# Gather phase of layer 0: ten split places of eighteen instead of eight, in runs of two, with the rows rounded further ahead

**Profiler page.** How to read it: one execution, slowest core, us unless ns; L and a number is a source line. 1 busy time by engine, 2 the same in 40 slices (tenths; PEclk the granted TensorE clock), 3 DMA queues, 4 the chain that set the end, 5 groups by cost and what they waited for, 6 DMA issues and landing times. The chain is left out here.

```text
span 2544.8 us, 42637 instructions
## 1 busy us (share of the span) xinstructions
PE 2282.8 (90%) x9657; PEld 1482.6 (58%) x9658; DVE 1356.8 (53%) x2153; ACT 953.6 (37%) x1664; POOL 1554.2 (61%) x1729
## 2 busy tenths in 40 slices
PE   4999999999999999799996399999999999999974
PEld 2666666666666666688885255554454444545454
DVE  5555555555555555533337555554555545555457
ACT  2455555555555555555546311111111111111135
POOL 6777777777777775000002477777777777777723
PEclk9999999999999999899996699999999999999986
DMA  8788788887888876333316777777777777777758
GB/s 265 236 244 251 235 258 247 240 255 234 253 250 242 258 235 207 105 97 97 96 49 218 249 208 220 223 214 222 215 223 223 214 223 216 222 221 217 224 158 305
DMA packets 180571, 545.11 MB, mean 214 GB/s; under 512 B 48787, under 2 KB 51178, under 8 KB 175794
## 3 DMA queue, kind: packets, MB, share of 16 engines
q0 software_dynamic: 125120, 410.09, 55.0%
q1 hardware_dynamic: 33880, 78.23, 10.0%
q10 hardware_dynamic: 21544, 56.48, 6.7%
HBM read 493.06 MB, written 51.62 MB: 214 GB/s over the span
## 5 line engine op out<-in xcount | busy, mean ns | idle before, releaser
L796 PE MATMUL psum<-ring,select 128*125 x2600 | 1248.5, 600 | 49.3 <-SPq L531 41.1
L563 POOL DMA_INDIRECT ring<-x_d,staged x782 | 756.6, 968 | 251.8 <-issue 223.4
L563 POOL DMA_INDIRECT ring<-x_in,staged x782 | 742.5, 950 | 254.4 <-issue 225.9
L796 PEld LDWEIGHTS psum<-ring,select 128*125 128x125 f32 x2600 | 465.5, 187 | 432.9 <-issue 388.1
L894 ACT ACTIVATE rows_hi<-ring 128x512 fp32r x500 | 312.1, 625 | 583.0 <-SPq L531 478.2
L662 DVE TENSOR_TENSOR rows_lo<-ring,psum 128x512 fp32r<-128x512 f32 x400 | 269.3, 684 | 273.8 <-ACT psum L896 272.6
L829 PE MATMUL psum<-sumsT_hi,w_hi 128*128 128x250 f32 x1248 | 400.1, 321 | 4.3 <-DVE sumsT_lo L685 4.3
L781 PE MATMUL psum<-rows_hi,select_r 128*125 128x512 f32 x500 | 340.8, 682 | 56.9 <-DVE rows_lo L662 53.7
L829 PE MATMUL psum<-sumsT_lo,w_hi 128*128 128x250 f32 x1248 | 349.9, 280 | 0.0
L829 PE MATMUL psum<-sumsT_hi,w_lo 128*128 128x250 f32 x1248 | 348.1, 279 | 0.0
L829 PEld LDWEIGHTS psum<-sumsT_hi,w_hi 128*128 128x128 f32 x1248 | 236.9, 190 | 36.1 <-issue 32.6
(11 more groups left out here) (170 smaller groups left out, 2361.1 us busy)
## 6 DMA issues: line engine op xcount, KB each, us to landing
hidden_d<-of_layer ACTq DMA_DIRECT2D x25, 1000.0 KB, 5.5
act_f<-hidden_d SPq DMA_DIRECT2D x24, 1000.0 KB
ring<-x_in,staged POOLq DMA_INDIRECT x782, 3.8
ring<-x_d,staged POOLq DMA_INDIRECT x782, 3.7
own<-x_in ACTq DMA_DIRECT2D x50, 224.0 KB
own<-x_d ACTq DMA_DIRECT2D x50, 224.0 KB
ring<-x_d SPq DMA_DIRECT2D x10, 1120.0 KB
x_d<-done_r SPq DMA_DIRECT2D x9, 1120.0 KB
```

The lines of the kernel that those rows point to most:

```text
L563: nc.gpsimd.indirect_dma_start(slot(s), None, table, bass.IndirectOffsetOnAxis(ap=staged[:, s:s + 1], axis=0)).then_inc(gathered[s], 16)
L796: whole = nc.tensor.matmul(agg(h), select[h][:, WHOLE_AT.index(p), :], of_chunk(pe, first, place), start=False, stop=n + 1 == WINDOW, skip ...
```

**Starting point.**

| what | measured |
|---|---|
| median of three runs | 2546.53 us |
| profiled execution: its time, its span | 2546.8 us, 2544.8 us |
| span 100 to 1000 us (layer 0's gather phase): PE busy | 855.06 us of 900 |
| the same stretch: DVE, ACT, POOL busy | 496.57, 491.54, 674.92 us |
| the same stretch: granted clock of TensorE | 1.00 |
| POOL's 782 gathers of layer 0 (L563), busy and idle before them | 742.5 and 254.4 us |
| PE, 60 to 1000 us, idle until rows_lo came | 47.0 us in 47 waits |
| last gather of layer 0 issued at, last sums of layer 0 read at | 1000.38 us, 1034.0 us |

**Reference program.**

```python
# N = 6250 nodes, D = 512, 100000 edges sorted by dst, hidden 1024, all fp32
def layer0(x, src, dst, eps, W1, b1, g1, be1, W2, b2, g2, be2):
    agg = segment_sum(x[src], dst, N)
    h = (1.0 + eps) * x + agg
    h = relu(batch_norm(h @ W1 + b1, g1, be1))
    h = relu(batch_norm(h @ W2 + b2, g2, be2))
    return x + h

def layer1(x, src, dst, W, b, gamma, beta):
    agg = segment_sum(x[src], dst, N)
    h = where(indeg > 0, agg, x) @ W.T + b
    return batch_norm(relu(h), gamma, beta)

x = layernorm(x + layer0(x, ...))
out = layernorm(x + layer1(x, ...))
```

**Patch.** In layer 0 ten places are split instead of eight: places 0, 1, 3, 4, 6, 7, 9, 10, 12 and 13. TensorE's order becomes a whole place followed by two split ones: 2, 0, 1, 5, 3, 4, 8, 6, 7, 11, 9, 10, 14, 12, 13, 15, 16, 17. The buffers of rounded rows grow from eight to ten. The turning of the sums (before the third place) and the products (after nine places and at the end in tile 0, after six and twelve in tile 1) keep their positions. VectorE makes the first two low parts of a tile before it reads the last sums; ScalarE rounds three rows instead of two before high_part. Layer 1 keeps its order, written out in a branch of its own. Four small constants move into one tensor.

```diff
-        self.SPLIT = (8, 2)
+        self.SPLIT = (10, 2)
...
-        return [2 * k + 1 for k in range(self.SPLIT[layer])]
+        return [3 * (k // 2) + k % 2 if layer == 0 else 2 * k + 1 for k in range(self.SPLIT[layer])]
...
+        if layer == 0:
+            order = []
+            for k, p in enumerate(whole):
+                order += [p] + split[2 * k:2 * k + 2]
+            return order
...
@@ vector
-                        read_sums(v, tiles(pair, 1), 1)
-                        low_rows(v, 0, first[0], 0, 2)
-                        low_part(v)
...
-                        low_rows(v, 0, first[0], 2, 5)
-                        selection(v, 1, tiles(i, 1), first[1])
-                        low_rows(v, 0, first[0], 5, SPLIT)
-
-                        read_sums(v, tiles(i, 0), 0)
-                        low_rows(v, 1, first[1], 0, 4)
...
+                        if layer == 0:
+
+                            low_rows(v, 0, first[0], 0, 2)
+                            read_sums(v, tiles(pair, 1), 1)
+                            low_rows(v, 0, first[0], 2, 3)
+                            low_part(v)
+                            low_rows(v, 0, first[0], 3, 7)
+                            selection(v, 1, tiles(i, 1), first[1])
+                            low_rows(v, 0, first[0], 7, SPLIT)
+
+                            low_rows(v, 1, first[1], 0, 2)
+                            read_sums(v, tiles(i, 0), 0)
+                            low_rows(v, 1, first[1], 2, 6)
+                            next_selection()
+                            low_rows(v, 1, first[1], 6, 8)
+                            statistics(v, pair, 0, KM // 2)
+                            low_rows(v, 1, first[1], 8, SPLIT)
...
@@ scalar
-                        high_rows(i, v, 0, first[0], 0, 2)
-                        high_part(v)
-                        load_own(v, tiles(i, 0), 0)
-                        load_own(v, tiles(i, 1), 1)
-                        high_rows(i, v, 0, first[0], 2, 6)
-                        read_product(v, pair, 0)
-                        high_rows(i, v, 0, first[0], 6, SPLIT)
-
-                        high_rows(i, v, 1, first[1], 0, 2)
-                        read_product(v, pair, 1)
                         if layer == 0:
-                            high_rows(i, v, 1, first[1], 2, 5)
+                            high_rows(i, v, 0, first[0], 0, 3)
+                            high_part(v)
+                            load_own(v, tiles(i, 0), 0)
+                            load_own(v, tiles(i, 1), 1)
+                            high_rows(i, v, 0, first[0], 3, 7)
+                            read_product(v, pair, 0)
+                            high_rows(i, v, 0, first[0], 7, SPLIT)
+                            high_rows(i, v, 1, first[1], 0, 2)
+                            read_product(v, pair, 1)
+                            high_rows(i, v, 1, first[1], 2, 6)
                             read_product(v, pair, 2)
-                            high_rows(i, v, 1, first[1], 5, SPLIT)
+                            high_rows(i, v, 1, first[1], 6, SPLIT)
                             read_product(v, pair, 3)
```

More of the change, by code:

```diff
@@ L637, in selection @@
                     dve.wait_ge(local_done[h], 2 * v + 2)
[L638 to L647, removed]
+                    mixed = 3 * SPLIT // 2 if layer == 0 else 2 * SPLIT
@@ new lines, in selection @@
+                    among, rest = mixed - SPLIT, WINDOW - mixed
+                    if layer == 0:
+                        by_three = local[h][:, 0:mixed].rearrange("p (j t) -> p j t", t=3)
+                        nc.vector.tensor_tensor(select_r[h][:].rearrange("p (j t) n -> p j t n", t=2),
+                                                m.column_ps[:, None, None, :].broadcast_to([P, among, 2, z.NT]),
+                                                by_three[:, :, 0:2, None].broadcast_to([P, among, 2, z.NT]), ALU.is_equal
+                                                ).then_inc(select_done[h], 1)
+                        whole_local = by_three[:, :, 2:3]
+                    else:
+                        by_two = local[h][:, 0:mixed].rearrange("p (j t) -> p j t", t=2)
+                        nc.vector.tensor_tensor(select_r[h][:], m.column_ps[:, None, :].broadcast_to([P, SPLIT, z.NT]),
+                                                by_two[:, :, 1:2].broadcast_to([P, SPLIT, z.NT]), ALU.is_equal
+                                                ).then_inc(select_done[h], 1)
+                        whole_local = by_two[:, :, 0:1]
@@ L648, in selection @@
+                    nc.vector.tensor_tensor(select[h][:, 0:among, :], m.column_ps[:, None, :].broadcast_to([P, among, z.NT]),
+                                            whole_local.broadcast_to([P, among, z.NT]), ALU.is_equal)
+                    nc.vector.tensor_tensor(select[h][:, among:, :], m.column_ps[:, None, :].broadcast_to([P, rest, z.NT]),
+                                            local[h][:, mixed:, None].broadcast_to([P, rest, z.NT]), ALU.is_equal
                                             ).then_inc(select_done[h], 1)
@@ L713, in _ @@
                         first = [first_chunk(dve, tiles(i, h), g) for h in range(2)]
-                        read_sums(v, tiles(pair, 1), 1)
-                        low_rows(v, 0, first[0], 0, 2)
-                        low_part(v)
-                        if layer == 1:
-                            counts(v, 0)
-                        low_rows(v, 0, first[0], 2, 5)
-                        selection(v, 1, tiles(i, 1), first[1])
-                        low_rows(v, 0, first[0], 5, SPLIT)
-                        read_sums(v, tiles(i, 0), 0)
@@ L724, in _ @@
-                        low_rows(v, 1, first[1], 0, 4)
-                        if layer == 1:
-                            counts(v, 1)
[L727 to L731, removed]
@@ L732, in _, with next_selection @@
-                        low_rows(v, 1, first[1], 6, SPLIT)
+                        next_pair = within(dve, (v + 1) // groups, z.PAIRS, "v counts below pairs times groups")
+                        def next_selection():
+                            selection(v + 1, 0, tiles(next_pair, 0),
+                                      first_chunk(dve, tiles(next_pair, 0), dve.snap((v + 1) % groups)))
+                        if layer == 0:
+                            low_rows(v, 0, first[0], 0, 2)
[12 more added lines that the diff above has]
+                            low_rows(v, 1, first[1], 8, SPLIT)
+                        else:
+                            read_sums(v, tiles(pair, 1), 1)
+                            low_rows(v, 0, first[0], 0, SPLIT)
+                            low_part(v)
+                            counts(v, 0)
+                            selection(v, 1, tiles(i, 1), first[1])
+                            read_sums(v, tiles(i, 0), 0)
+                            low_rows(v, 1, first[1], 0, SPLIT)
+                            counts(v, 1)
+                            next_selection()
+                            statistics(v, pair, 0, KM // 2)
@@ L935, in _ @@
                         first = [first_chunk(act, tiles(i, h), g) for h in range(2)]
-                        high_rows(i, v, 0, first[0], 0, 2)
-                        high_part(v)
-                        load_own(v, tiles(i, 0), 0)
-                        load_own(v, tiles(i, 1), 1)
-                        high_rows(i, v, 0, first[0], 2, 6)
-                        read_product(v, pair, 0)
-                        high_rows(i, v, 0, first[0], 6, SPLIT)
-                        high_rows(i, v, 1, first[1], 0, 2)
-                        read_product(v, pair, 1)
-                        if layer == 0:
-                            high_rows(i, v, 1, first[1], 2, 5)
+                        if layer == 0:
+                            high_rows(i, v, 0, first[0], 0, 3)
[8 more added lines that the diff above has]
+                            high_rows(i, v, 1, first[1], 2, 6)
                             read_product(v, pair, 2)
-                            high_rows(i, v, 1, first[1], 5, SPLIT)
+                            high_rows(i, v, 1, first[1], 6, SPLIT)
                             read_product(v, pair, 3)
+                        else:
+                            high_rows(i, v, 0, first[0], 0, SPLIT)
+                            high_part(v)
+                            load_own(v, tiles(i, 0), 0)
+                            load_own(v, tiles(i, 1), 1)
+                            read_product(v, pair, 0)
+                            high_rows(i, v, 1, first[1], 0, SPLIT)
+                            read_product(v, pair, 1)
                         act.reg_mov(before, i)
@@ L1439, in gnn_kernel @@
         m.column, m.ident = sb("column", [P, P]), sb("ident", [P, P])
-        m.self_weight, m.zeros, m.ones = sb("self_weight", [P, 1]), sb("zeros", [P, P], BF16), sb("ones", [P, z.TILES], BF16)
```

(5 more changed lines are left out.)

**After the run.** New time over old: 1.114, so slower.

The changed kernel takes 2836.07 us (median of eight runs, 2826.67 to 2840.11) against 2545.68 us (median of eight) for the kernel before: a ratio of 1.114, 95% interval 1.1125 to 1.1156, 290 us slower. The forecast was 2725 us, with 2785 us as its upper bound; the direction was right and the size was not.

The account below looks back on a forecast made before the run. TensorE was taken to bound layer 0's gather phase (busy 855 of 900 us), with ScalarE's program having to supply its rows. Plus 4.2, 2.1, 0.4 and 0.8 us made 7.5 per pair, 185 us; forecast 2725 us, range 2630 to 2785.

Parts of the forecast that it names:

- the four more split places save TensorE 1.8 us of work per pair: Layer 0, TensorE: a split place costs about 0.44 us less than a whole one, 44 us saved over 25 pairs.
- ScalarE's 4.9 us of idle time behind product 3: ScalarE after product 3: the next pair's first row starts 5.7 us later, 4.88 of them idle, taken as fixed.
- the last sums, read behind two low parts, delay the turn: VectorE reads the last sums at about 9 us, the turn ends near 11, and row 3 begins near 13.
- product 0 stands behind two more rows: Product 0 stands behind six split places instead of four, ending near 20.7 us instead of 16.5, plus 4.2.
- each reading of a product is followed by rows that TensorE already needs: ScalarE reads each product before making rows: plus 2.1 us up to product 1, 0.4 to product 2, 0.8 to product 3.
- The sum of 7.5 us per pair: Layer 0's added time per pair, the saved 1.8 us already in it; 185 us over 25 pairs.
- The count of 25 pairs: Layer 0's loss of 7.5 us per pair was taken over 25 pairs, 185 us.
- The range, 2630 to 2785 us: Whole kernel: range around the forecast of 2725 us, with a chance of 0.88 for slower by over 0.2%.

**Why the forecast had the direction right and the size wrong.**

The main cause of the 290 us: the new places ask for rounded rows sooner than ScalarE's program can deliver them, so that TensorE, which multiplies them, stands and waits. Ten split places in runs of two, put into the old program of VectorE and ScalarE, gave 2978.7 us; making each row cheaper for ScalarE (one rounded copy instead of two), with TensorE's order and work as they are, brought the changed kernel from 2836.1 down to 2689.2 us. TensorE's waits for low parts grew from 47.0 to 211.3 us over the gather phase. Whether the number of split places or their standing in runs of two costs more was not tried. In what follows a pair is two tiles of nodes, row 3 is the fourth split place of its first tile (counted from 0), a part of a pair runs from one of ScalarE's readings of the four products with W1 to the next, and the turn is TensorE's turning of the sums of the previous pair.

- **That the four more split places save TensorE 1.8 us of work per pair, and that this does not count.** Right in kind. In a stretch at full clock three whole places take 2.58 us, and a whole place with two split ones 1.78 us; a split place is thus 0.40 us cheaper, 1.6 us per pair. TensorE was the busiest engine before (855 of 900 us), and what a pair waits for is now ScalarE's rows; its busy share falls to 727 of 900 us. Per pair its busy time even rises, from 37.6 to 41.4 us, as part of its work ran at half clock, and its idle time rises from 2.0 to 9.8 us.
- **That ScalarE's 4.9 us of idle time behind product 3 is fixed and no wait for a landing.** Borne out as far as its length goes. In the two pairs looked at in the changed kernel it is 4.7 and 4.2 us, and over all pairs the first row starts 5.4 us behind product 3 where it was 5.7, although pairs last 11.7 us longer. POOL meanwhile waits for TensorE to free slots, so the rows should have landed long before; the profile names a landing as the releaser in one of the two pairs and none in the other. Whether the hidden block's store or the loop's end fills it was not tried.
- **That the last sums, read behind two low parts, delay the turn.** Right as a mechanism: with the old places and the new engine order TensorE waited 80.9 us for the sums in 21 pairs and the kernel took 2633.1 us, 85 us over the kernel before. With the new places, giving the sums their old position back won only 35 us: TensorE then waited 3.1 us for row 3 in one piece, and in 18 of 24 pairs the work behind that wait ran at half clock. The eight pairs in which product 0 came earliest had it 19.7 to 20.7 us behind product 3, the other sixteen 21.9 to 22.5 us, against 23.0 us on average in the changed kernel. That the clock alone took the rest back was not tried.
- **That product 0 stands behind two more rows, and that each reading of a product is followed by rows that TensorE already needs.** Right in kind. The four parts of a pair, from one product's reading to the next, were put at 20.7, 11.2, 7.6 and 7.6 us. On average they measured 23.0, 12.4, 7.9 and 7.9. With product 0 moved from behind nine places to behind six it was read 2.6 us earlier on average, and the kernel took 2754.0 us.
- **The sum of 7.5 us per pair. This step failed:** it measured 11.65 us. Two things are in the missing 4.15 us. The first is a term that the sum did not hold, the clock. The forecast priced every place at the pace of the trace before, whose granted clock was 1.00. Most of the new waits of 1.8 to 2.7 us are followed by stretches at 0.50, in which the turn takes 1.91 instead of 1.05 us and a whole place 1.91 instead of 1.02. With small products of zeros in those waits the clock was 0.98 and the kernel took 2796.9 us: 39 us, 1.8 us per pair. As the clock still fell in some pairs of that run, it may be up to 2.4 us. The Trainium skill, "TensorE: Matmul & The Clock Gate", section "HAM oscillation — how this bites in real kernels", describes this pattern, in which a wait in each step of a loop lets the clock fall and each step starts cold. The trace agrees for the turn, which was slowed in all 24 pairs (1.28 to 1.91 us). The example of the Trainium skill there has waits of 3 to 5 us; here 1.8 to 2.7 us did it, though not every time: behind row 7 the clock fell in 13 of 24 pairs after the same wait of 2.04 to 2.06 us. The second is the parts themselves, 1.7 to 2.4 us: with the fillers they still measured 21.8, 11.8, 7.9 and 7.9 us on average, and 21.1, 11.8, 7.9 and 7.9 in a pair whose clock stayed up. Of these, row 3 starts 13.3 us behind product 3 with the fillers, where the forecast had 13 (14.1 without fillers). From there to the reading of product 0 it is 8.4 us for 7.7, and from product 0 to product 1 it is 11.8 us for 11.2. What makes these stretches longer than forecast was not looked for further.
- **The count of 25 pairs.** Right: 24 periods of 11.65 us and 12.9 us in the first pair give 292.5 us, where 290 were measured. The forecast's own sum, 185 us on 2546.5, makes 2732 us and not 2725; that is 7 us of the 111 us by which it missed.
- **The range, 2630 to 2785 us.** It allowed for a smaller loss more than for a larger one, 95 us down and 60 us up. In every kernel tried here in which TensorE waited more, its clock was lower too (0.86 to 0.95, and 0.98 with fillers), which adds to a loss; the range had nothing for that.

**What to carry to other kernels.**

Before trading an engine's time for an operand that another engine makes, walk the maker's program through one period and ask how many operands are ready at each point of use, not only whether the sum of its work fits. Where a supplier takes turns between making operands and reading results, the number of operands used in front of each result counts as well as their price: moving one result's position won 82 us here, and making the operands cheaper 147. Where new waits like the ones here (1.8 to 3.1 us) fall on TensorE, put the work behind them at half clock into the sum as well.

**What was not expected of the hardware.**

- Waits of TensorE of 1.8 to 2.7 us were in most cases enough for the granted clock to fall to 0.50, for about 4 us in the pair looked at, and this at two or three places of a pair. The same wait of 2.04 to 2.06 us did it in 13 of 24 pairs. Per pair, 94 products of zeros (128 columns; 34 of them took 2.14 us) in those waits kept the clock at 0.98 over 900 us; behind the 2.05 us of waiting that remained before row 3 the next whole place was still slowed in nine of 24 pairs.
- Reading the sums 2.4 us earlier was worth nothing in one pair looked at, because it merged two waits of TensorE into one of 3.09 us, and 4 us at 0.50 followed; on average it was worth 1.2 us per pair.
- VectorE's subtraction of a 128x512 fp32 tile took the same with one operand in PSUM (686 ns on average) as with both in SBUF (691 ns on average).
